# An experts' stage with w1 and w3 as TensorE's held operand, and gated rows that come out transposed

### Which function is being tuned?

```python
def _L0_ffn_ref(hidden_states, gate_w, w1, w2, w3):
    # E = 8 experts, F = 512, H = 128
    x = hidden_states.reshape(-1, H)
    logits = x @ gate_w.T
    routing_weights, selected = phi_routing(logits)      # top 2
    wte = jnp.zeros((T, E), x.dtype).at[jnp.arange(T)[:, None], selected].add(routing_weights)
    for e in range(E):
        h = jax.nn.silu(x @ w1[e].T) * (x @ w3[e].T)
        out = out + wte[:, e:e + 1] * (h @ w2[e].T)
```

### What was edited?

TensorE now holds a 128x128 block of w1 or w3 and streams the 128 columns of `xsT` past it, four blocks for each of the two, so that the hidden width comes out on the partitions. The gated product then has the form in which w2's product takes it, and the four transposes on TensorE and ScalarE's copy of them are gone. The expert's 512 columns of w1 and of w3 are first copied to a fixed place (`w13`), two tiles ahead: w1's by ScalarE, w3's by VectorE, each of which reads the expert from the table into a register of its own. w2's product goes to two banks (5 and 6) in turn instead of two halves of bank 6, and may run two tiles ahead of VectorE's copy. VectorE now copies the result of tile j before it gates tile j+2.

```diff
@@ -192,7 +192,8 @@
         xsT = free[:, 4 * ROW:4 * ROW + 2 * P].rearrange("p (b n) -> p b n", b=2)
         sl = zabs
         gg = zpos
-        gT = decays[:, 0, :].rearrange("p (b c n) -> p b c n", b=2, c=FC)
+
+        w13 = u
         ys = aoT[:, 0:4 * D].rearrange("p (b d) -> p b d", b=4)
         spare = sb("spare", [P, 8])
         place = sb("place", [P, 8])
...
@@ -412,6 +413,9 @@
 
             for b in range(4):
                 sp.wait_ge(s[f"y_out{b}"], NT // 4 * 16)
+            sp.wait_ge(s["up_ps"], 1 + 2 * (NT + 2))
+            sp.wait_ge(s["w1_sb"], NT + 4)
+            sp.wait_ge(s["w3_sb"], NT + 4)
             for b in range(4):
                 results_in(b, b)
             for g in range(G):
@@ -561,7 +565,7 @@
 
             with pool.Fori(0, NT // 8) as it:
                 for b in range(8):
-                    pool.wait_ge(s["y_sb"], 1 + it * 8 + b + 1)
+                    pool.wait_ge(s["y_sb"], 2 + it * 8 + b + 1)
                     plain(pool)
                     pool.indirect_dma_start(y2[:, :], bass.IndirectOffsetOnAxis(ap=dest[:, b:b + 1], axis=0),
                                             ys[:, b % 4, :], None).then_inc(s[f"y_out{b % 4}"], 16)
@@ -832,20 +836,29 @@
                 act.wait_ge(s["up_ps"], 1 + 2 * j + 1)
                 A(sl[:, b, :], bank[b], ACT.Silu).then_inc(s["silu_sb"], 1)
 
+            def hold_w1(j, b):
+                e = act.value_load(table[0:1, 0, bass.ds(j, 1)], min_val=0, max_val=E - 1)
+                A(w13[:, b, 0, :], w1[:, bass.ds(e, 1), :].rearrange("p a f -> p (a f)"), ACT.Copy).then_inc(s["w1_sb"], 1)
+
             nc.scalar.preload_act_table_set("silu_and_others")
+            act.wait_ge(s["table_sb"], 1)
+            act.wait_ge(s["w13_load"], 32)
+            hold_w1(0, 0)
+            hold_w1(1, 1)
             x_out(0, 0)
             x_out(1, 1)
             silu(0, 0)
             act.wait_ge(s["up_ps"], 1 + 2)
             x_out(2, 0)
+            hold_w1(2, 0)
             silu(1, 1)
+            hold_w1(3, 1)
             with act.Fori(0, NT // 2) as it:
                 for b in range(2):
                     j = it * 2 + b
-                    act.wait_ge(s["gT_ps"], j + 1)
-                    A(gT[:, b], bank[4 + b].rearrange("p (c n) -> p c n", c=FC), ACT.Copy).then_inc(s["gT_sb"], 1)
                     x_out(j + 3, 1 - b)
                     silu(j + 2, b)
+                    hold_w1(j + 4, b)
             nc.scalar.preload_act_table_set("natural_log_exp_and_others")
             act.wait_ge(s["gap_sb"], 1)
             A(gexp, gap, ACT.Exp, scale=-1.0).then_inc(s["gexp_sb"], 1)
@@ -877,7 +890,7 @@
         def _(dve):
             v_ = nc.vector
             TT = v_.tensor_tensor
-            early(dve, "gate_sb y_sb")
+            early(dve, "gate_sb y_sb y_sb")
             dve.wait_ge(s["pool_const"], 20)
             v_.tensor_copy(identb[:, :], ident[:, :]).then_inc(s["dve_const"], 1)
             v_.tensor_reduce(out=hot[:, :], in_=ident[:, :].rearrange("p (h d) -> p h d", h=H), axis=AX.X, op=ALU.add).then_inc(s["dve_const"], 1)
@@ -1186,6 +1199,10 @@
                 dve.wait_ge(s["silu_sb"], j + 1)
                 TT(gg[:, b, :], sl[:, b, :], bank[2 + b], ALU.mult).then_inc(s["gate_sb"], 1)
 
+            def hold_w3(j, b):
+                e = dve.value_load(table[0:1, 0, bass.ds(j, 1)], min_val=0, max_val=E - 1)
+                v_.tensor_copy(w13[:, b, 1, :], w3[:, bass.ds(e, 1), :].rearrange("p a f -> p (a f)")).then_inc(s["w3_sb"], 1)
+
             def destinations(j, load, turn, slot):
                 dve.wait_ge(s[f"xs_load{load}"], turn * 16 + 16)
                 second = xs[:, load, D + 1:D + 2]
@@ -1221,19 +1238,26 @@
             def eight_tiles(it):
                 for b in range(8):
                     j = it * 8 + b
-                    gate(j + 2, b % 2)
                     dve.wait_ge(s["y_ps_s"], j + 1)
                     if not (isinstance(it, int) and b < 4):
                         dve.wait_ge(s[f"y_out{b % 4}"], (2 * it + b // 4) * 16)
-                    v_.tensor_copy(ys[:, b % 4, :], bank[6][:, b % 2 * P:(b % 2 + 1) * P]).then_inc(s["y_sb"], 1)
+                    v_.tensor_copy(ys[:, b % 4, :], bank[5 + b % 2][:, 0:P]).then_inc(s["y_sb"], 1)
+                    gate(j + 2, b % 2)
+                    hold_w3(j + 4, b % 2)
                     destinations(j + 3, (b + 3) % 4, 2 * it + (b + 3) // 4, (b + 3) % 8)
                     if isinstance(it, int):
                         gate_gaps(b)
 
+            dve.wait_ge(s["table_sb"], 1)
+            dve.wait_ge(s["w13_load"], 32)
+            hold_w3(0, 0)
+            hold_w3(1, 1)
             for j in range(3):
                 destinations(j, j, 0, j)
             gate(0, 0)
+            hold_w3(2, 0)
             gate(1, 1)
+            hold_w3(3, 1)
             eight_tiles(0)
             with dve.Fori(1, NT // 8) as it:
                 eight_tiles(it)
@@ -1671,48 +1695,47 @@
                 pe.wait_ge(s["xsT_sb"], j)
                 TR(bank[7][:, b * P:(b + 1) * P], xs[:, load, 0:D], ident[:, :]).then_inc(s["xsT_ps"], 1)
 
-            def up(j, b):
-                e = pe.value_load(table[0:1, 0, bass.ds(j, 1)], min_val=0, max_val=E - 1)
+            def up(j, b, again=False):
+
+                if again:
+                    pe.wait_ge(s["gate_sb"], j)
                 pe.wait_ge(s["xsT_sb"], j + 1)
-                MM(bank[b], xsT[:, b, :], w1[:, bass.ds(e, 1), :].rearrange("p a f -> p (a f)"), start=True, stop=True).then_inc(s["up_ps"], 1)
-                MM(bank[2 + b], xsT[:, b, :], w3[:, bass.ds(e, 1), :].rearrange("p a f -> p (a f)"), start=True, stop=True).then_inc(s["up_ps"], 1)
-
-            def gated_t(j, b):
-                pe.wait_ge(s["gate_sb"], 1 + j + 1)
+                pe.wait_ge(s["w1_sb"], j + 1)
                 for c in range(FC):
-                    last = TR(bank[4 + b][:, c * P:(c + 1) * P], gg[:, b, c * P:(c + 1) * P], ident[:, :])
-                last.then_inc(s["gT_ps"], 1)
+                    last = MM(bank[b][:, c * P:(c + 1) * P], w13[:, b, 0, c * P:(c + 1) * P], xsT[:, b, :], start=True, stop=True)
+                last.then_inc(s["up_ps"], 1)
+                pe.wait_ge(s["w3_sb"], j + 1)
+                for c in range(FC):
+                    last = MM(bank[2 + b][:, c * P:(c + 1) * P], w13[:, b, 1, c * P:(c + 1) * P], xsT[:, b, :], start=True, stop=True)
+                last.then_inc(s["up_ps"], 1)
 
             def down(j, b):
                 e = pe.value_load(table[0:1, 0, bass.ds(j, 1)], min_val=0, max_val=E - 1)
-                pe.wait_ge(s["gT_sb"], j + 1)
+                pe.wait_ge(s["gate_sb"], 1 + j + 1)
                 pe.wait_ge(s["y_sb"], 1 + j)
                 for c in range(FC):
-                    last = MM(bank[6][:, b * P:(b + 1) * P], gT[:, b, c, :], w2[:, bass.ds(e, 1), c, :].rearrange("p a d -> p (a d)"),
+                    last = MM(bank[5 + b][:, 0:P], gg[:, b, c * P:(c + 1) * P], w2[:, bass.ds(e, 1), c, :].rearrange("p a d -> p (a d)"),
                               start=(c == 0), stop=(c == FC - 1))
                 last.then_inc(s["y_ps_s"], 1)
 
             pe.wait_ge(s["table_sb"], 1)
-            pe.wait_ge(s["w13_load"], 32)
             pe.wait_ge(s["w2_load"], 16)
             rows_t(0, 0, 0, 0)
             rows_t(1, 1, 0, 1)
             up(0, 0)
             rows_t(2, 0, 0, 2)
             up(1, 1)
-            gated_t(0, 0)
             with pe.Fori(0, NT // 4) as it:
                 for b in range(4):
                     j = it * 4 + b
                     rows_t(j + 3, 1 - b % 2, it + (b + 3) // 4, (b + 3) % 4)
-                    up(j + 2, b % 2)
-                    gated_t(j + 1, 1 - b % 2)
+                    up(j + 2, b % 2, True)
                     down(j, b % 2)
 
             def sums(g):
                 at(pe, "fin_sb", S * (g - 3))
                 if not g:
-                    at(pe, "y_sb", 1 + NT)
+                    at(pe, "y_sb", 2 + NT)
                 o = bank[g % 4].rearrange("p (s d) -> p s d", s=S)
                 MM(o, ident[:, :], x2_all[:, g * S:g * S + S, 0:D], start=True, stop=False)
                 for k in range(2):
```

More of the change, by code:

```diff
@@ L227, in build @@
         tail tail_store table_sb table_link gap_sb gexp_sb gate_link
-        xs_load0 xs_load1 xs_load2 xs_load3 xsT_ps xsT_sb up_ps silu_sb gate_sb gT_ps gT_sb y_ps_s y_sb place_sb dest_sb y_out0 y_out1 y_out2 y_out3
+        xs_load0 xs_load1 xs_load2 xs_load3 xsT_ps xsT_sb up_ps w1_sb w3_sb silu_sb gate_sb y_ps_s y_sb place_sb dest_sb y_out0 y_out1 y_out2 y_out3
         yk_load0 yk_load1 yk_load2 yk_load3 yk_sb acc_ps f_stat f_var f_log f_rstd fin_sb fin_store0 fin_store1""".split()
```

### Where does the old version spend its time?

The page is one execution under the profiler, slowest core; times in us unless marked ns, Lnnn a source line. Parts: engine busy times, 40 slices in busy tenths (PEclk is TensorE's granted clock), DMA queues, the critical chain, the costliest instruction groups (busy, mean ns, idle before and its releaser), DMA issues.

```text
span 1098.4 us, 28085 instructions
## 1 busy us (share of the span) xinstructions
PE 951.8 (87%) x9703; PEld 539.7 (49%) x9704; DVE 680.6 (62%) x1371; ACT 717.0 (65%) x2212; POOL 581.6 (53%) x395
## 2 busy tenths in 40 slices
PE   6788989889889898988989878877819999999997
PEld 2344544445454454445435444543516666666662
DVE  1276687667677777767767775687644444444437
ACT  2587886877797787778777775865814444444446
POOL 2498368549729945953983596295151333233220
PEclk9899999999999999989989999988958999999999
DMA  4515104200600510150050014003031111111135
GB/s 117 120 38 135 30 2 103 63 9 15 155 12 23 115 50 12 47 120 14 20 127 28 12 51 98 5 19 155 13 133 35 44 39 43 43 39 43 43 106 153
DMA packets 69227, 66.69 MB, mean 61 GB/s; under 512 B 9728, under 2 KB 63104, under 8 KB 68736
## 3 DMA queue, kind: packets, MB, share of 16 engines
q1 hardware_dynamic: 63856, 55.59, 20.3%
q0 software_dynamic: 4352, 8.99, 2.3%
q10 hardware_dynamic: 912, 0.67, 0.3%
HBM read 49.09 MB, written 16.13 MB: 59 GB/s over the span
## 4 chain that ended last, share of the span: by engine, by line
PE 45%; POOL 20%; issue 19%; ACT 7%; DVE 5%; DMA 1%; SPq 0%; POOLq 0%; DVEq 0%; ACTq 0%
POOL prob L494 7%; PE pair_a L1677 6%; PE pair_b L1678 6%; PE bank L1691 6%; ACT prob L692 5%; POOL hst L494 5%; POOL xg L526 4%; PE y_ps L1400 3%; PE y_ps L1683 3%; PE pair_b L1480 3%; PE bank L1298 2%; PE y_ps L1480 2%; PE bank L1491 2%; PE pair_a L1514 2%; POOL qk L499 1%
## 5 line engine op out<-in xcount | busy, mean ns | idle before, releaser
L651 ACT ACTIVATE decays<-w,a_neg 128x256 f32<-128x256 f32 x512 | 220.5, 510 | 25.8 <-DVE hst L920 17.4
L566 POOL DMA_INDIRECT y<-aoT,dest x72 | 69.3, 962 | 173.5 <-DVE aoT L1228 169.2
L494 POOL TENSOR_TENSOR hst<-hst,c_rep 128x1024 f32<-128x1024 f32 x64 | 151.4, 2372 | 13.2 <-DVE hst L920 12.3
L494 POOL TENSOR_TENSOR prob<-prob,c_rep 128x1024 f32<-128x1024 f32 x56 | 132.3, 2369 | 7.7 <-DVE prob L920 7.1
L526 POOL DMA_INDIRECT xg<-x_all,pos x64 | 65.4, 1022 | 91.7 <-DVE pos L1066 80.5
L1187 DVE TENSOR_TENSOR zpos<-zabs,pair_b 128x512 f32<-128x512 f32 x74 | 50.8, 686 | 81.3 <-PE pair_b L1678 80.2
L692 ACT ACTIVATE prob<-pair_b,nmax 128x128 f32<-128x128 f32 x256 | 90.4, 399 | 12.6 <-DVE nmax L974 12.5
L920 DVE TENSOR_TENSOR_SCAN prob<-decays,pair_b 128x1024 f32<-128x1024 f32 x32 | 72.9, 2279 | 29.2 <-issue 18.5
L692 ACT ACTIVATE prob<-y_ps,nmax 128x128 f32<-128x128 f32 x256 | 90.8, 415 | 0.0
L920 DVE TENSOR_TENSOR_SCAN prob<-decays,pair_a 128x1024 f32<-128x1024 f32 x32 | 73.0, 2282 | 24.8 <-issue 14.3
L1400 PE MATMUL y_ps<-hst,sum 128*32 128x256 f32 x512 | 72.5, 433 | 10.3 <-POOL prob L494 10.3
(11 more groups left out here) (281 smaller groups left out, 2162.5 us busy)
## 6 DMA issues: line engine op xcount, KB each, us to landing
w<-d_dram SPq DMA_DIRECT2D x64, 256.0 KB, 6.4
c_rep<-c_dram SPq DMA_DIRECT2D x64, 128.0 KB, 3.7
qk<-xg SPq DMA_DIRECT2D x79, 65.0 KB, 1.9
d_dram<-zpos SPq DMA_DIRECT2D x8, 512.0 KB, 3.2
xn<-in_x SPq DMA_DIRECT2D x8, 256.0 KB, 3.1
cn<-in_ctx SPq DMA_DIRECT2D x8, 256.0 KB, 3.4
mask_b<-in_mask SPq DMA_DIRECT2D x8, 256.0 KB, 3.3
w<-in_w1T SPq DMA_DIRECT2D x1, 2048.0 KB, 7.9
```

The costliest lines, as they stand in the source:

```text
L494: g_.tensor_tensor(by_state(ring(k)), by_state(ring(k)), c_rep[:, :, toks[r]].rearrange("p q (i t) -> p i q t", i=2), ALU.mult).then_inc(s ...
L566: pool.indirect_dma_start(y2[:, :], bass.IndirectOffsetOnAxis(ap=dest[:, b:b + 1], axis=0), ys[:, b % 4, :], None).then_inc(s[f"y_out{b % ...
L651: last = A(by_state(decays[:, k % 2, :])[:, :, q, :], delta_rep[:, b, toks[r]].rearrange("p (i t) -> p i t", i=2), ACT.Exp, scale=a_neg[:, ...
```

### How long did it take before?

| | before |
|---|---|
| median of three runs | 1102.76 us |
| profiled execution, its own time | 1100.28 us |
| its span in the profile | 1098.4 us |
| TensorE matmul busy | 951.8 us (87%) |
| TensorE weight load busy | 539.7 us (49%) |
| VectorE busy | 680.6 us (62%) |
| ScalarE busy | 717.0 us (65%) |
| GpSimd busy | 581.6 us (53%) |
| first expert product starts at | 823.6 us |

### What was predicted before the run?

TensorE was taken to set the experts' stage's pace: 3.16 - 0.43 + 0.08 = 2.81 us a tile (2.73 if weight loads hide), 25 to 31 us over 72 tiles; 27 off 1102.8 gave 1076 us, range 1067 to 1089.

### What happened to the run time?

Change in run time: -2.4%.

Four runs of the changed kernel gave a median of 1075.7 us (1068.71 to 1076.32), against 1101.59 us (1100.39 to 1105.46) for the kernel before on the same chip. The ratio is 0.9756, with a 95% interval from 0.9721 to 0.9791: 2.4% faster. The profiled execution took 1075.99 us, its span is 1074.1 us.

A forecast was written before the change was run, and what follows sets the result against it.

The forecast's parts named there:

- The sum: Experts' stage, one TensorE tile: 3.16 - 0.43 + 0.08 = 2.81 us; over 72 tiles 25 to 31 us, all on the path.
- 0.43 for the transposes: Experts' stage, TensorE: the four transposes of the gated rows go, taking 0.43 us off each tile.
- the 27 us that the forecast took off: Whole kernel: 27 us taken off 1102.8 us, giving 1076 us.
- fully hidden weight loads: Experts' stage, TensorE: if weight loads hide fully, a tile costs 2.73 us instead of 2.81.
- The term for the short form: Up-product on TensorE: sixteen short instructions at 0.11 us, each behind its weight load, take 1.80 us instead of 1.72.
- VectorE was forecast at 1.85 us a tile: Experts' stage, VectorE: 1.43 us plus a 0.42 us copy, with some gaps; what is added must stay under 2.8 us.
- The way to the other side: VectorE's queue: the expert's register load stalls it, 3.3 us a tile, kernel 1113 us; chance of slower 0.06.
- The bound: VectorE's register load at 1.2 us, against SyncE's 8.02/8 = 1.0 us for one such load plus a DMA.

### Why was the prediction right?

**The main cause.** TensorE is busy without a break in the experts' stage, and the change takes four transposes of 0.43 us together out of each of 72 tiles. With those four transposes put back alone, and everything else of the change kept, the tile went from 2.79 to 3.22 us (3.25 on the mean of 70 tiles) and the kernel from 1075.7 to 1103.4 us, which is 1.0019 (0.9992 to 1.0045) times the kernel before. The transposes taken out are the whole of the gain, and the short form of the up-product takes a little of it back.

**The sum.** The forecast was 2.81 us a tile: 3.16 less 0.43 for the transposes, and 0.08 more for the short form of the up-product. The tile measured 2.79 us. The 2.81 gives 0.35 x 72 = 25 us; the 27 us that the forecast took off lie between these 25 and the 31 of fully hidden weight loads, and no step gives them. The medians differ by 25.9 us against the 1101.59 us of the kernel before, and by 27.1 against the 1102.76 us that the forecast started from. That the kernel measured 1075.7 us where 1076 was forecast is nearer than the method reaches, and in part luck: its four runs lie 7.6 us apart, and the sum knew neither the start of the stage nor the scatter between executions.

The term for the short form was read from the pitch of w2's product, instructions of the same shape in the kernel before: 0.11 us each. It came out at 1.78 us for sixteen against 1.80 forecast; with the long form put back alone the up-product took 1.72 us, the tile 2.72 us and the kernel 1071.8 us. The weight loads in front of each short instruction are thus nearly hidden. The Trainium skill, TensorE: Matmul & The Clock Gate, section "Step-by-step: what each phase is for", says that TensorE can pull a weight load ahead of matmuls in flight when it goes to the background weight buffer. The trace agrees: weight loads are busy for 20.00 us of 20, and the up-product grew by only 0.06 us with twelve more of them.

**What did not matter.** The forecast let nothing but TensorE count. With w2's product put back into one bank and one tile ahead, the tile stayed at 2.79 us and the kernel took 1073.4 us. With the copies of w1 and w3 left out of the loop the tile stayed at 2.79 us and the kernel took 1072.1 us. ScalarE's removed copy gave nothing: with the four transposes back on TensorE and this copy still out, the whole gain was lost. Nor did the register load that TensorE no longer makes ahead of the up-product, as the long form of the up-product took 1.72 us with it and without it. VectorE was forecast at 1.85 us a tile; from its first start to its last end it took 1.90 us, gaps included.

**The way to the other side.** The fear was that reading the expert into a register stalls VectorE, at up to 1.2 us a tile. The trace of the changed kernel shows 0.14 us between the multiplication and the new copy in most tiles, the register load and the waits included, 0.51 us at the most, and some 0.89 us of idle time on VectorE in a tile. The bound came from eight small stores of SyncE, 1.0 us each; that figure holds the issue of a transfer too, and was far too wide for VectorE's register load.

**Where the spans differ from the sum.** The profiled spans differ by 1098.4 - 1074.1 = 24.3 us, less than the stage gained. From the first transpose of rows to the end the kernel before took 1098.4 - 821.65 = 276.8 us and the changed one 1074.1 - 825.76 = 248.3 us: 28.4 us less. The changed kernel's profiled execution entered the stage 4.1 us later, in code that the change doesn't touch. The kernel with w2's product put back, whose earlier stages are the same, entered at 821.47 us, as early as the kernel before, and the three other variants at 825.01 to 825.97. Up to 800 us the mean granted clock was 0.96 in the two that entered early and 0.95 in the four others. One execution of each doesn't settle whether this is scatter alone.

Of the 28.4 us, 71 tiles at 0.37 give 26.3. The start of the stage gives 2.8 more, as the first transpose of rows and that of tile 4 stand 12.1 us apart before and 9.3 after. The part after the last tile takes 0.7 us back, with 1098.4 - 1058.07 = 40.3 us before and 1074.1 - 1033.11 = 41.0 after. Of the 2.8 us at the start, 0.87 are the transposes of the gated rows of the first two tiles, which belong to the sum. Another 0.97 come from the second tile's up-product, which ran for the most part at the lower clock before (2.76 us) and at the full clock after (1.79 us).

### What carries over to other kernels?

Where TensorE is busy without a break, count its instructions' pitch from start to start and take away whole instructions; choosing which operand is held can make a product come out in the layout that the next one needs, and drop the transposes between. Price the new form by the nearest instruction of the same shape in the same trace, weight load included. Copies that this needs on other engines cost nothing here, where each engine's sum stayed below the tile's time (VectorE idled 0.89 us of 2.79) and they were made two tiles ahead; and a second bank or a longer lead brought nothing, since the old one was never waited for. Take the point forecast from the sum, and write down where another number comes from.

### What did the runs show of the hardware that was not expected?

GpSimd's scatter became longer though nothing in it changed: 959 ns on average before, 1133 ns after (each from 850 to 1030 us), and 957 ns again with VectorE's and ScalarE's copies out of the loop. Before and after:

```profile
L566 POOL DMA_INDIRECT y<-aoT,dest x57 | 54.7, 959 | 125.4 <-DVE aoT L1228 121.1 <-issue 4.3
...
L570 POOL DMA_INDIRECT y<-aoT,dest x65 | 73.7, 1133 | 107.8 <-DVE aoT L1244 104.1 <-issue 3.6
```

In the changed kernel it takes 1.20 us where it starts just after VectorE's 0.43 us copy of float32 between on-chip buffers (942.35 after 942.29), and 0.96 us where it starts first (970.34 before 970.43):

```profile
942.29 0.43 DVE L1204 COPY u<-w 128x512 f32 x1
942.35 1.20 POOL L570 DMA_INDIRECT y<-aoT,dest  x1 [1.59 <-DVE aoT L1244]
...
942.98 0.63 ACT L841 ACTIVATE u<-w 128x512 f32 x1
...
970.34 0.96 POOL L570 DMA_INDIRECT y<-aoT,dest  x1 [1.70 <-DVE aoT L1244]
970.43 0.43 DVE L1204 COPY u<-w 128x512 f32 x1 [0.27 <-issue]
...
970.87 0.63 ACT L841 ACTIVATE u<-w 128x512 f32 x1
```

The Trainium skill, SBUF — State Buffer, section "Who interferes with whom", says that a VectorE copy in a mode that uses two ports takes a port pair which it shares with GpSimd, and that the later one is blocked until the first ends. The trace agrees in part. With the copy first, the scatter is 0.24 us longer, where 0.37 us of the copy were left; with the scatter first, the copy starts 0.27 us after the multiplication instead of 0.14, but then runs inside the scatter's 0.96 us and doesn't wait for its end. ScalarE's copy overlaps the scatter in both cases, so it isn't what makes it longer. GpSimd has slack here and it costs nothing; in a kernel that GpSimd paces such a copy may not be free, which no run here tried.

The granted clock rose at different moments of the stage's start. TensorE had been idle for over 16 us, apart from a few transposes, and ran its first expert products at the 1.2 GHz level (a granted clock of 0.50), as these stretches of the kernel before and of the changed one show:

```profile
823.60:829.00 5.40, 5.39 (x7) 2.29 (x8) 1.19 (x4) 0.88 (x2) 0.00 (x0) 0.50 0.17 39
...
827.00:829.80 2.80, 2.80 (x15) 2.80 (x15) 0.70 (x5) 0.87 (x2) 0.00 (x0) 0.50 0.29 70
```

In the kernel before, the second and third product of w1 still differ: 1.91 us for two long instructions at 827.40, 1.02 us at 830.71. In the changed kernel it is 1.92 us for eight short ones at 827.00 and 1.06 us at 830.50. The slow stretch lasted into the second tile's products before, and ended with the first tile's after, which is part of the 2.8 us gained at the start. With the long form of the up-product alone put back, the kernel ran its first products of w1 in 1.91 us at 826.88 and its second in 1.02 us at 830.27, so the form of the product doesn't decide it; what does stays open.
